# The input of the MLP split into f16 parts ahead of its transposition, and transposed by DMAs instead of TensorE

### Which function is being tuned?

```python
def ln(x): return (x - mean(x)) / sqrt(var(x) + 1e-5)          # over the 256 channels

q, k, v = split(x @ Wqkv + bqkv, 3)                            # 16 heads of 16
qf, kf = features(q), features(k)       # unit vectors @ omega, minus node, clipped, exp, weighted: 64 features
out = causal_linear_attention(qf, kf, v)                       # in chunks of 128 tokens, divided by its sum
x = ln(x + out @ Wout + bout)
h = s0 * (concat([x, -x]) @ where(k0, 1, -1))                  # 512 -> 1024
h = s1 * ((relu(h) * 2) @ where(k1, 1, -1))                    # 1024 -> 1024
h = s2 * ((relu(h) * 2) @ where(k2, 1, -1))                    # 1024 -> 256
x = ln(x + h)
```

### Which lines change?

ScalarE now writes the high f16 part of `xln` with tokens still on partitions, two token tiles at a time, into `xh` (memory shared with two quarters of `probs`), ahead of its squares of `qk`. VectorE writes the low part from `xln` and the high part, between its drains of token tiles 0 and 1. SyncE issues four transposing DMAs a sequence, one for each token tile (128 tokens x 512 f16 values), from `xh` to `xlnT`, whose dimensions change places. TensorE no longer transposes `xln`, and `hidden0` waits for the four DMAs. The ring of the MLP's banks has two uses less in a pass. SyncE's program is written out for each sequence instead of looping, with each sequence's transposes ahead of the next load and of its own store.

```diff
-F_XT, F_L1, F_L2 = 0, 6, 6 + HT
+F_L1, F_L2 = 4, 4 + HT
 
 
 def f_l0(m):
-    return 2 + m - 2 * (m // 4)
+    return m - 2 * (m // 4)
...
-        xlnT = sb("xlnT", [P, KT, 2, T], F16)
+        xlnT = sb("xlnT", [P, 2, KT, T], F16)
...
+        xh = probs[:, 0:2, :, :].rearrange("p a h t -> p (a h t)").bitcast(F16).rearrange(
+            "p (t s c) -> p t s c", t=TT, s=2)
...
+            def turn_ln(f):
+                for half in range(2):
+                    sp.wait_ge(xh_low, f * 2 + half + 1)
+                    for t in (2 * half, 2 * half + 1):
+                        sp.dma_start(xlnT[:, :, :, t * P:(t + 1) * P].rearrange("p s k t -> p (s k) t"),
+                                     xh[:, t, :, :].rearrange("p s c -> p (s c)"), transpose=True
+                                     ).then_inc(xh_turned, 16)
+
             load(1, 0, 1)
-            with nc.Fori(0, B - 2, engines=[sp.engine], hint_back_edge=True) as i:
+            for i in range(B - 2):
+                turn_ln(i)
                 load(i + 2, i + 1, i + 2)
                 store(i, i * 2 + 2)
             for seq in (B - 2, B - 1):
+                turn_ln(seq)
                 store(seq, seq * 2 + 2)
...
-                if f is not None and a is not None:
-                    layernorm_out(f)
+                if f is not None:
+                    if a is not None:
+                        layernorm_out(f)
+                    for half in range(2):
+                        act.wait_ge(xln_ready, f * TT + 2 * half + 2)
+                        part = slice(2 * half, 2 * half + 2)
+                        act.activation(xh[:, part, 0, :], xln[:, part, :], ACT.Copy, scale=X_SCALE
+                                       ).then_inc(xh_high, 1)
                 if a is not None:
                     square(0, a)
                     square(1, a)
-                if f is not None:
-                    for k in range(KT):
-                        f_full(act, F_XT + k, f)
-                        act.activation(xlnT[:, k, 0, :], fring[F_XT + k][:, :], ACT.Copy, scale=X_SCALE
-                                       ).then_inc(f_high, 1)
...
-            def low(n, f, bank, hi, dst, taken, relu=True):
-
-                dve.wait_ge(f_high, f * (2 + 2 * HT) + n + 1)
-                stt(dst, bank, 0.0 if relu else X_SCALE, hi,
-                    ALU.max if relu else ALU.mult, ALU.subtract).then_inc(taken, 1)
+            def low(n, f, bank, hi, dst, taken):
+
+                dve.wait_ge(f_high, f * 2 * HT + n + 1)
+                stt(dst, bank, 0.0, hi, ALU.max, ALU.subtract).then_inc(taken, 1)
+
+            def xh_lows(f):
+                for half in range(2):
+                    part = slice(2 * half, 2 * half + 2)
+                    dve.wait_ge(xh_high, f * 2 + half + 1)
+                    stt(xh[:, part, 1, :], xln[:, part, :], X_SCALE, xh[:, part, 0, :], ALU.mult, ALU.subtract
+                        ).then_inc(xh_low, 1)
...
                     qkv(0, a)
+                if f is not None:
+                    xh_lows(f)
                 if a is not None:
                     qkv(1, a)
                     norms(0, a)
                     norms(1, a)
                     guess_norms(0, range(0, 2), a, steps)
-                if f is not None:
-                    for k in range(KT):
-                        low(k, f, fring[F_XT + k][:, :], xlnT[:, k, 0, :], xlnT[:, k, 1, :], f_drained[F_XT + k],
-                            False)
...
-            def turn_ln(f):
-                pe.wait_ge(xln_ready, f * TT + TT)
-                for k in range(KT):
-                    n = F_XT + k
-                    f_bank_free(n, f)
-                    for t in range(TT):
-                        ins = turn(fring[n % F_RING][:, t * P:(t + 1) * P], xln[:, t, k * P:(k + 1) * P],
-                                   ident[:, :])
-                    ins.then_inc(f_filled[n % F_RING], 1)
-
             def hidden0(f):
-                for k in range(KT):
-                    f_taken(F_XT + k, f)
+                pe.wait_ge(xh_turned, (f + 1) * TT * 16)
...
-                            ins = mm(l0_bank(m), w0[:, k, m * P:(m + 1) * P], xlnT[:, k, part, :],
+                            ins = mm(l0_bank(m), w0[:, k, m * P:(m + 1) * P], xlnT[:, part, k, :],
                                      start=(k + part == 0)
...
                         project_in(t, a)
-                if f is not None:
-                    turn_ln(f)
                 if a is not None:
                     project_in(TT - 1, a)
```

More of the change, by code:

```diff
@@ L205, in build @@
         f_high = sem("f_high")
+        xh_high = sem("xh_high")
+        xh_low = sem("xh_low")
+        xh_turned = sem("xh_turned")
         sq_ready = sem("sq_ready")
@@ L288, in load @@
             def load(seq, turned, kept):
-                src = x_v[bass.ds(seq, 1)].rearrange("o p t c -> p (o t) c")
+                src = x_v[seq]
                 sp.wait_ge(xres_ready, kept)
@@ L296, in store @@
             def store(seq, made):
-                dst = out_v[bass.ds(seq, 1)].rearrange("o p t c -> p (o t) c")
+                dst = out_v[seq]
                 sp.wait_ge(y_ready, made)
                 sp.dma_start(dst, y[:, :, :]).then_inc(stored, 16)
+            def turn_ln(f):
[5 more added lines that the diff above has]
+                                     ).then_inc(xh_turned, 16)
             load(1, 0, 1)
-            with nc.Fori(0, B - 2, engines=[sp.engine], hint_back_edge=True) as i:
+            for i in range(B - 2):
+                turn_ln(i)
                 load(i + 2, i + 1, i + 2)
@@ L593, in mlp_gains @@
                 st.sync()
-            def low(n, f, bank, hi, dst, taken, relu=True):
-                dve.wait_ge(f_high, f * (2 + 2 * HT) + n + 1)
-                stt(dst, bank, 0.0 if relu else X_SCALE, hi,
-                    ALU.max if relu else ALU.mult, ALU.subtract).then_inc(taken, 1)
+            def low(n, f, bank, hi, dst, taken):
[7 more added lines that the diff above has]
+                        ).then_inc(xh_low, 1)
             def hidden_first(tiles, f):
                 for m in tiles:
-                    low(2 + m, f, l0_bank(m), h0[:, m, 0, :], h0[:, m, 1, :], l0_taken_sem(m))
+                    low(m, f, l0_bank(m), h0[:, m, 0, :], h0[:, m, 1, :], l0_taken_sem(m))
             def hidden(m, f):
                 b = (F_L1 + m) % F_RING
-                low(2 + HT + m, f, fring[b][:, :], h1[:, m, 0, :], h1[:, m, 1, :], f_drained[b])
+                low(HT + m, f, fring[b][:, :], h1[:, m, 0, :], h1[:, m, 1, :], f_drained[b])
             def qkv(t, a):
```

### Where does the old version spend its time?

One profiled execution on the slowest core, in us unless ns is written; L12 is line 12 of the kernel. 1 busy time (PEld: TensorE's weight loads), 2 busy tenths in 40 slices (PEclk: granted clock), 3 DMA queues, 4 the chain that ended last, 5 costly groups with the idle time before them and its releaser, 6 DMA issues.

```text
span 1480.4 us, 33392 instructions
## 1 busy us (share of the span) xinstructions
PE 1404.0 (95%) x12928; PEld 875.7 (59%) x12928; DVE 1076.2 (73%) x2386; ACT 585.5 (40%) x1038; POOL 300.8 (20%) x542
## 2 busy tenths in 40 slices
PE   5689999999999999999999999999999999999977
PEld 3454746657475664747657474665747566474644
DVE  4686777867777786877778677786777778687763
ACT  1435244352533534254353524434353353424411
POOL 4312040301304021040401204030030402204010
PEclk8699999999999999999999999999999999999989
DMA  3000000000000000000000000000000000000000
GB/s 109 15 2 15 1 28 0 14 14 0 28 0 28 0 14 14 0 28 0 14 14 14 14 0 28 0 14 14 0 28 0 28 0 14 14 0 16 2 15 15
DMA packets 21971, 20.63 MB, mean 14 GB/s; under 512 B 3256, under 2 KB 21560, under 8 KB 21944
## 3 DMA queue, kind: packets, MB, share of 16 engines
q1 hardware_dynamic: 21536, 20.26, 4.2%
q10 hardware_dynamic: 408, 0.00, 0.0%
HBM read 11.87 MB, written 8.39 MB: 14 GB/s over the span
## 4 chain that ended last, share of the span: by engine, by line
PE 83%; DVE 12%; issue 3%; ACT 1%; DMA 0%; POOL 0%; DVEq 0%; SPq 0%; POOLq 0%
PE fring L902 30%; PE ring L952 9%; PE fring L914 8%; PE ring L860 7%; PE ring L937 5%; PE o_ps L981 5%; PE ring L1009 4%; PE s_ps L999 3%; PE ring L962 3%; PE o_ps L986 3%; PE fring L886 2%; DVE xnT L640 1%; PE o_ps L886 1%; ACT h L409 1%; PE s_ps L886 1%
## 5 line engine op out<-in xcount | busy, mean ns | idle before, releaser
L902 PE MATMUL fring<-h,w 128*128 128x512 f16 x2048 | 467.6, 379 | 0.0
L902 PEld LDWEIGHTS fring<-h,w 128*128 128x128 f16 x2048 | 192.9, 98 | 263.5 <-issue 45.5
L373 POOL TENSOR_TENSOR y<-y,mv 128x512 f32<-128x512 f32 x30 | 31.2, 1041 | 1004.5 <-DVE rs L800 932.1
L478 ACT ACTIVATE feat<-feat,cst 128x512 f32<-128x512 f32 x256 | 184.2, 722 | 114.5 <-DVE feat L758 114.5
L647 DVE TENSOR_TENSOR probs<-ring,causal 128x512 f32<-128x512 f32 x256 | 162.7, 683 | 83.4 <-PE ring L952 83.4
L598 DVE SCALAR_TENSOR_TENSOR h<-fring,h 128x512 f16<-128x512 f32 x192 | 130.7, 687 | 106.8 <-ACT h L409 104.8
L758 DVE TENSOR_SCALAR feat<-ring,cst 128x512 f32<-128x512 f32 x256 | 189.5, 802 | 19.1 <-PE ring L937 19.1
L860 PE MATMUL ring<-wqkv_sb,xT 128*128 128x512 f32 (+1 forms) x512 | 179.6, 501 | 3.3 <-DMA bqkv_sb<-in_bqkv 2.2
L952 PE MATMUL ring<-feat 64*128 64x128 f32 x2048 | 148.6, 287 | 1.2 <-DVE feat L758 0.9
L409 ACT ACTIVATE h<-fring 128x512 f16<-128x512 f32 x192 | 113.4, 590 | 89.9 <-PE fring L902 61.5
L860 PEld LDWEIGHTS ring<-wqkv_sb,xT 128*128 128x128 f32 x512 | 95.7, 194 | 81.6 <-issue 68.2
(11 more groups left out here) (121 smaller groups left out, 1714.3 us busy)
## 6 DMA issues: line engine op xcount, KB each, us to landing
x_land<-in_x SPq DMA_DIRECT2D x16, 512.0 KB, 3.4
out<-y SPq DMA_DIRECT2D x16, 512.0 KB, 2.9
h<-in_k SPq DMA_DIRECT2D x1, 1024.0 KB, 8.3
wqkv_sb<-in_Wqkv SPq DMA_DIRECT2D x1, 768.0 KB, 6.3
h<-in_k SPq DMA_DIRECT2D x1, 512.0 KB, 6.6
bqkv_sb<-in_bqkv SPq DMA_DIRECT2D x1, 384.0 KB, 6.8
om<-in_omega SPq DMA_DIRECT2D x16, 4.0 KB, 3.5
wout_sb<-in_Wout SPq DMA_DIRECT2D x1, 256.0 KB, 2.7
```

The source lines that it names most:

```text
L478: act.activation(feat[:, 4 * half + g, w, :], feat[:, 4 * half + g, w, :], ACT.Exp, bias=col(BIAS_K if w else BIAS_Q)).then_inc(feat_ready, 1)
L902: ins = mm(fring[n % F_RING][:, :], w1[:, k, m * P:(m + 1) * P], h0[:, k, part, :], start=(k + part == 0), stop=(k == HT - 1 and part == 1))
```

### How fast was the old version?

| What | Value |
|---|---|
| median of 3 runs | 1481.31 us (1481.28 to 1481.42) |
| the profiled execution, its span | 1482.18 us, 1480.4 us |
| TensorE (PE) busy | 1404.0 us, 95% |
| VectorE (DVE) busy | 1076.2 us, 73% |
| ScalarE (ACT) busy | 585.5 us, 40% |
| GpSimd (POOL) busy | 300.8 us, 20% |
| chain that ended last | PE 83%, DVE 12%, issue 3%, ACT 1%, DMA 0% |
| stores of `y`, 16 of 512 KB | 2.9 us from issue to landing |
| loads of `x`, 16 of 512 KB | 3.4 us from issue to landing |
| granted TensorE clock, mean | 0.98 of full speed |

### What was predicted before the run?

TensorE, busy 95% of the span, sets the pace. A first-layer start 4 us late, plus 1.5 us for the clock, less about 1.3 us from later waits, is near 4 us for each of 16 sequences, 64 us: 1545 us, range 1500 to 1600.

### Did it help?

The edit cost 6.1% of the run time.

The changed kernel took 1570.51 us (median of 4 runs, 1568.45 to 1575.85) where the kernel before took 1481.3 us: the ratio is 1.061, with a 95% interval of 1.058 to 1.0641. That is 89.2 us slower. The profiled execution of the changed kernel took 1575.85 us, with a span of 1574.1 us.

What follows compares the result with a forecast made beforehand.

Steps and rivals of the forecast that it cites:

- The DMA chain: Ahead of the first MLP layer: transposes queue in SyncE behind the last output's store, so the layer starts 4 us late.
- The issue: SyncE's four DMA issues behind the store, ahead of the first MLP layer: at least 0.39 us each, reaching 460.3 us.
- the landing: Arrival of the last transposed part after its issue: 2.9 us, as the store takes, so 463.2 us at the earliest.
- surcharge: Extra time of a transposing DMA over a plain one, to issue and to land: 0.5 us for each of four.
- VectorE's share: VectorE's two subtractions ahead of its second projection drain stay at 1.29 us; TensorE's last projection starts hardly earlier.
- The clock's price: After idling, TensorE's first eight matmuls take 3.34 instead of 1.89 us, adding 1.5 us to each sequence.
- What later waits give back: TensorE's later waits on VectorE shrink and return about 1.3 us of each sequence's delay.
- The last sequence: Charged like every other of the 16 sequences, near 4 us.
- The other side: Transposes land before 460 us, TensorE never waits, 1.04 us saved 16 times: 1465 us; chance of over 0.2% faster 0.05.

### Why was the prediction right, and where its steps missed?

The forecast was 1545 us (1500 to 1600) and slower; it came to 1570.51 us, slower by 89.2 us where 64 had been forecast.

**The main cause.** The MLP's input now arrives later than TensorE wants it. In each pass but the first the first MLP layer starts 16.6 instead of 11.6 us after the pass begins, when the last of four transposing DMAs has landed. With those DMAs issued for the first sequence only, the kernel took 1523.92 us, so they account for 46.6 of the 89.2 us. Most of that is their place in SyncE's queue behind the store of the last output: with the transposes ahead of the store and all of them kept, the kernel took 1532.74 us, only 8.8 us more than with none behind the first sequence. What is left without the DMAs is VectorE running late beside GpSimd. With GpSimd's finishing of the output `y` moved out of the way too, the kernel took 1491.1 us, 32.8 us less. In a pass at full clock 1.27 of 2.2 us of this were VectorE's two low parts (2.56 to 1.29 us) and 0.94 us its short steps behind the norms, which met GpSimd's next work less. With neither DMAs nor (but for 4 columns of 256) low parts it took 1479.3 us, no slower than the 1480.17 us of the kernel before on the same chip. These are what each removal gave in turn; in the changed kernel itself VectorE's part is largely hidden behind the DMAs, and its short steps hardly meet GpSimd.

**The DMA chain was the right mechanism.** The prediction said that SyncE, which issues in order, sends the transposes behind the store of the last output, whose data are ready late. So it was: the store went out 9.05 us into the pass and the first transpose 0.43 us behind it. With the transposes put ahead of the store, and nothing else changed, the kernel took 37.8 us less, and the first layer started at 14.8 us.

**The issue was undersized, the landing oversized.** The prediction had at least 0.39 us for an issue, and about 0.9 us with its surcharge, and thought that a transposing DMA must land later than a plain one. Four issues kept SyncE for 5.5 us, 1.27 us each at the median, and a transpose, which carries a quarter of the store's bytes, was there 2.5 us from its issue, where the store of 512 KB took 3.4 us. No run shows the surcharge of 0.5 us: the issue took 0.9 us more than a plain one. That the two errors partly cancel is luck: the start was put 15.5 us into the pass and came at 16.6 us. A page of the Trainium skill, VectorE: DVE Perf Modes, section The three transpose paths, gives 1309 ns for a 128x128 bf16 transposition through the DMA and 390 ns on TensorE. The trace here has a duration of that size, but for the issue of one DMA of 128x512 f16 values, and it adds up over four issues.

**VectorE's share was undersized.** The prediction had VectorE's two instructions stay as they were, at 1.29 us. Reading `xln` and the high part from SBUF, they took 2.56 us beside GpSimd and 1.29 us with GpSimd's work elsewhere; GpSimd's last step on `y` took 1.37 instead of 1.04 us. This put TensorE's last projection at 10.2 instead of 9.0 us, behind a wait of 1.92 us. While the DMAs are late, this wait is hidden: with VectorE draining its second token tile ahead of the low parts the wait was gone and the kernel took 1585.61 us. Without the DMAs it is the next limit: the same order then gave 1521.65 us, not the 1465 to 1478 us that had been expected of it, because TensorE waited up to 2.5 us in the middle of the first layer instead, for a VectorE whose low parts still took 2.56 us and two of whose short steps took 1.10 and 1.09 us instead of 0.20.

The Trainium skill, SBUF — State Buffer, section Who interferes with whom, says: "A DVE instruction with two SBUF inputs contends with a GpSimd instruction that reads SBUF". The trace agrees, with 2.56 us beside GpSimd and 1.29 us alone, and before the change the low parts, with one input in PSUM, took 1.29 us beside GpSimd's short steps on the norms. In the changed kernel eight low parts of the MLP's hidden layers, also with one input in PSUM, ran wholly beside GpSimd's multiplications of 128x512 values, and each took 0.69 us.

**The clock's price was at the low end and charged too often.** The prediction charged 1.5 us in each pass, read from eight matmuls. In six passes the fall from 2.4 to 1.2 GHz fell on the last projection (4.54 instead of 2.85 us), whose end was waited out anyway, and those passes took 92.4 us; in seven it fell on the first layer behind 3.45 us of idle time, and they took 93.8 to 95.3 us, which is 1.4 to 2.9 us more. Against 87.95 us a pass cost 4.5 us or 5.9 to 7.3 us, where about 4 us had been forecast.

**What later waits give back was oversized.** The prediction had later waits of TensorE on VectorE shrink and give 1.3 us of the delay back in each pass. The stretch from the first to the second layer took 7.0 us in the passes of 92.4 us and 7.5 us before: 0.5 us came back.

**The last sequence was counted like the others.** With no attention beside it, the whole chain is exposed: 15.2 us instead of 4.2 us from the last normalized tile to the first layer, 11 us more in one place. In the profiled execution 14 passes were 74.0 us longer in all, 5.3 us each, and this sequence with the attention ahead of it 17.8 us; these two make up nearly all of the distance to the forecast of 16 times 4 us.

**The other side did not come near.** For the kernel to get faster, the transposes had to be landed 10.5 us into the pass. The second low part isn't even written before 9.6 us there, and even with no DMAs and next to no low parts the second layer began 0.1 us earlier, not 1.04. TensorE waited 0.85 us for VectorE in the middle of the first layer there, where it had waited 0.42 us before the change.

### What carries over to other kernels?

Moving a transposition off a full TensorE can pay only if its input is ready a whole DMA chain ahead of its use: here that chain is the queue of whatever the issuing engine sends first, 1.27 us for each issue one after the other, and the landing, 7.1 us from the first issue to TensorE's start, against 1.04 us on TensorE. Even with the DMAs left out nothing was saved here, as TensorE reached VectorE's next limit sooner; so look at the wait behind the one that goes. Put such DMAs ahead of a store that nobody waits for; that alone was worth 37.8 us. And an instruction whose operand moves from PSUM to SBUF can double in time if GpSimd works beside it; look at what GpSimd does in that stretch before moving it there.

### What did the runs show of the hardware that was not expected?

- A transposing DMA of 128x512 f16 values occupied SyncE for 1.27 us (median of 64, 1.25 to 1.60), a plain DMA of 512 KB for 0.38 us; from issue to landing the transposing one took 2.5 us, the plain store 3.4 us.
- VectorE's subtraction of 128x512 values with both tensor inputs in SBUF took 0.69 us alone and up to 1.53 us beside GpSimd; two in a row took 1.29 and 2.56 us. GpSimd's multiplication beside it went from 1.04 to 1.37 us.
- VectorE's short steps on 128x64 values, with one tensor input, took 0.20 us, and up to 1.10 us beside GpSimd's multiplications of 128x512 values. Of 128 such steps 16 took over 0.5 us in the kernel before, 2 in the changed kernel, and 24 without the transposing DMAs of the later sequences.
- A wait of 1.9 us ahead of a projection was followed by the fall of the clock on that projection in six passes and not in seven others of the same execution. Which kind a pass is makes up to 2.9 us. Behind the 3.45 us of idle time that came in those seven, the first layer's first eight matmuls took 3.2 to 3.6 us instead of 1.9 us each time.
